# The loads of later stages issued in the first stage's block instead of in the block of constants

**Profile.** How to read it: one execution, slowest core, us unless ns; L and a number is a source line. 1 busy time by engine, 2 the same in 40 slices (tenths; PEclk the granted TensorE clock), 3 DMA queues, 4 the chain that set the end, 5 groups by cost and what they waited for, 6 DMA issues and landing times. The chain is left out here.

```text
span 2254.8 us, 72522 instructions
## 1 busy us (share of the span) xinstructions
PE 1981.2 (88%) x29879; PEld 1473.9 (65%) x29880; DVE 1377.9 (61%) x4046; ACT 872.7 (39%) x1566; POOL 621.7 (28%) x1224
## 2 busy tenths in 40 slices
PE   2888888887999999949799999997888857999977
PEld 1666666665888888738577777776777744455455
DVE  1677777774667666633477777775455535666546
ACT  0444344343444444402234444442455423445422
POOL 1233333333112222220431111111222235555422
PEclk9999999998999999969799999998999977999999
DMA  6000000002000000011100000000000000000000
GB/s 253 1 0 0 0 0 0 0 0 89 2 3 8 6 6 5 8 41 53 29 15 0 0 0 0 0 0 1 1 0 0 0 1 1 0 0 0 1 5 33
DMA packets 21017, 31.72 MB, mean 14 GB/s; under 512 B 3115, under 2 KB 15060, under 8 KB 20424
## 3 DMA queue, kind: packets, MB, share of 16 engines
q1 hardware_dynamic: 18312, 24.22, 3.0%
q0 software_dynamic: 2624, 6.36, 0.9%
HBM read 21.33 MB, written 9.44 MB: 14 GB/s over the span
## 5 line engine op out<-in xcount | busy, mean ns | idle before, releaser
L1090 DVE RECIPROCAL x_rden<-x_den 128x256 f32<-128x256 f32 x64 | 112.2, 1753 | 62.9 <-ACT x_den L1035 60.6
L2094 DVE TENSOR_REDUCE f_q_pad<-f_rows_ps 128x16 f32<-128x2048 f32 x32 | 73.4, 2293 | 75.4 <-PE f_rows_ps L1876 75.4
L1391 POOL TENSOR_TENSOR t_rstd<-t_mv,g_consts 128x1 f32<-128x1 f32 x32 | 33.5, 1048 | 296.6 <-DVE t_mv L1610 296.6
L1797 POOL TENSOR_TENSOR f_gain<-f_gain,g_consts 128x20 f32<-128x20 f32 x32 | 114.1, 3566 | 2.5
L1595 DVE RECIPROCAL t_rden<-t_den 128x256 f32<-128x256 f32 x64 | 111.0, 1735 | 3.7 <-ACT t_den L1557 3.7
L2000 ACT ACTIVATE f_probs<-f_cols_ps 128x1024 f32<-128x1024 f32 x64 | 62.0, 1021 | 81.9 <-PE f_cols_ps L1894 81.9
L2000 ACT ACTIVATE x_probs<-x_cols_ps 77x1024 f32<-77x1024 f32 x64 | 61.8, 1015 | 53.5 <-PE x_cols_ps L1899 53.5
L1550 ACT ACTIVATE t_w_a<-t_score_ps 128x1024 f32<-128x1024 f32 x64 | 65.6, 1025 | 41.5 <-PE t_score_ps L1457 38.5
L1588 DVE SCALAR_TENSOR_TENSOR t_w_a<-t_w_a,g_consts 128x1024 f32<-128x1024 f32 x64 | 77.1, 1205 | 3.4 <-ACT t_w_b L1551 3.4
L530 ACT ACTIVATE a_probs<-a_wide_ps 128x1024 f32<-128x1024 f32 x64 | 62.0, 1021 | 29.4 <-PE a_wide_ps L388 29.4
L2094 DVE TENSOR_REDUCE x_q_pad<-x_rows_ps 128x16 f32<-128x1232 f32 x32 | 46.2, 1443 | 42.7 <-PE x_rows_ps L1876 42.7
(11 more groups left out here) (429 smaller groups left out, 5546.6 us busy)
## 6 DMA issues: line engine op xcount, KB each, us to landing
g_m_w<-in_m_w SPq DMA_DIRECT2D x2, 2048.0 KB, 18.2
expert_slots<-x_zero SPq DMA_DIRECT2D x8, 320.0 KB, 3.3
m_tok<-expert_slots SPq DMA_DIRECT2D x8, 320.0 KB, 3.3
expert_results<-m_res SPq DMA_DIRECT2D x8, 320.0 KB, 2.7
g_x<-in_x SPq DMA_DIRECT2D x4, 512.0 KB, 5.8
out<-g_x SPq DMA_DIRECT2D x8, 256.0 KB, 2.0
g_ctxT<-in_ctxT SPq DMA_DIRECT2D x1, 1232.0 KB, 10.1
g_x_wkv<-in_x_wkv SPq DMA_DIRECT2D x1, 1024.0 KB
```

The lines of the kernel that those rows point to most:

```text
L1090: dve.reciprocal(rden[:, PAIR * u:PAIR * (u + 1), :], den[:, PAIR * u:PAIR * (u + 1), :]).then_inc(inverted[u], 1)
L1797: own(pool.tensor_tensor(gain[:], gain[:], G.c_mhalf[:].broadcast_to([P, QK]), ALU.pow))
L2094: dve.tensor_reduce(q_pad[:, par, :, :, HD].rearrange("p c l -> p l c"), rows_ps[:, :, 0:GROUPS * KEYS].rearrange("p l (c k) -> p l c k", ...
```

**Old kernel.**

| what | us |
|---|---|
| median of 3 runs (lowest, highest) | 2261.24 (2252.52, 2262.06) |
| the profiled execution's own time | 2256.57 |
| its span in the profile | 2254.8 |
| TensorE busy, of the span | 1981.2 (88%) |
| VectorE busy | 1377.9 (61%) |
| ScalarE busy | 872.7 (39%) |
| GpSimd busy | 621.7 (28%) |
| mean granted TensorE clock | 0.956 of full speed |

**Reference program.**

```python
x = _layernorm(x + _L0_attn_ref(x, ...))                      # stage 1: causal attention, compressed + picked + window
x = _layernorm(x + _L0_xattn_ref(x, ctx_1024, mask, ...))     # stage 2: cross attention on a context of 77 tokens
x = _layernorm(x + _L0_ffn_ref(x, Wr, W1, W2))                # 8 experts of 128 x 512
x = _layernorm(x + _L1_attn_ref(x, ...))                      # Taylor attention
x = _layernorm(x + _L1_xattn_ref(x, ctx_1024, ctx_1024, ...))
x = _layernorm(x + _L1_ffn_ref(x, ...))
```

**Modification.** The issues of all groups of weights but "a0" leave the first block and stand in a new SyncE part of the first stage's block. Their order among themselves is the same, and so are their semaphores and the waits of the engines that use them.

```diff
@@ def layer0_attention(nc, G):
         block = stack.enter_context(nc.Block())
+
+        @block.sync
+        def _(sp):
+            for group in WEIGHTS:
+                if group != "a0":
+                    for name in WEIGHTS[group]:
+                        sp.dma_start(G.weights[name][:], G.dram[name]).then_inc(G.loaded[group], 16)
 
         @block.gpsimd
         def _(pool):
@@ def decoder(nc, dram, out, nb):
-            "nb": nb, "dram": dram, "out": out,
+            "nb": nb, "dram": dram, "out": out, "weights": weights,
...
                 for k in range(X_LOADS):
                     sp.dma_start(G.x[:, k * n:(k + 1) * n, :], dram["x"][:, k * n:(k + 1) * n, :]).then_inc(G.loaded["x"], 16)
-                for group in WEIGHTS:
-                    if group != "a0":
-                        for name in WEIGHTS[group]:
-                            sp.dma_start(weights[name][:], dram[name]).then_inc(G.loaded[group], 16)
```

**Effect.** Change in run time: -1.1%.

| what | before | after |
|---|---|---|
| median (lowest, highest), us | 2258.34 (2252.52, 2262.06), 4 runs | 2234.0 (2227.56, 2237.69), 4 runs |
| ratio of the times | | 0.9892, 95% interval 0.987 to 0.9914 |
| the profiled execution's own time, us | 2256.57 | 2227.56 |
| its span, us | 2254.8 | 2225.8 |

The kernel became faster by 24.3 us by these medians (19 to 29 us by the interval of the ratio); the two traces differ by 29.0 us. 2233 us was predicted.

A forecast was written before the change was run, and what follows sets the result against it. The prediction took the stage's start as bound by SyncE's issuing ahead of the first block's barrier: 29.9 us off, less 1 for x and 1 for code fetches, about 28, so 2261.2 - 28 = 2233 us, between 2223 and 2243.

The forecast's parts named there:

- The stage's start is bound by SyncE's issues: First block's end: it ends only when SyncE has issued its last load; moving later issues takes 29.9 us off the front.
- The moved issues are hidden: First stage's block: about 30 us of SyncE issuing stays but is hidden, later weights being unwanted for hundreds of microseconds.
- The first copy of x then waits 0 to 2 us, 1 in the sum: First stage's start: x copy ready at about 11.9 us, x complete perhaps only at 12 to 14; 1 us lost.
- 1 us for the traffic beside the stage and for code fetches: First stage's setup and first turns: code fetches share the DMA engines and may be held up; 1 us allowed, an estimate.
- 14 MB of loads beside the stage: First stage's setup and first turns: 14 MB of loads pass beside them at 408 GB/s with the DMA engines full.
- The sum of 28 us: Whole kernel: 29.9 - 1 - 1 = about 28 us gained, so 2261.2 - 28 = 2233 us.
- The rival: First stage's start: full DMA engines delay code and x until near 37 us; 2262 us; chance of within 0.5% 0.04.

**Why the prediction was right.**

The main cause of the gain is one barrier. The first block of the kernel holds only loads and four casts, and it ends with a barrier that SyncE reaches when it has issued its last load. Before, the 28 loads of later stages were issued there, until 36.78 us, and the first computing stage started at 37.19 us. With these issues in the stage's own block, where SyncE has nothing else to do, the last issue ahead of the barrier ends at 6.88 us and the stage starts at 7.29 us: 29.9 us earlier. The time fell from 2258.34 to 2234.0 us (ratio 0.9892, 0.987 to 0.9914). The prediction was 2233 us in a range of 2223 to 2243.

Point by point:

- *The stage's start is bound by SyncE's issues, and the change takes 29.9 us off it.* Right: 37.19 to 7.29 us. It is shown by dose too. With only the last 13 of the 28 loads moved, the first block's last issue ended at 19.00 us and the stage started at 19.40; the median was 16.0 us below that of before. Landing plays no part: the last load left in that block landed only at 37.2 us, 17.8 us behind the start of the stage.
- *The moved issues are hidden.* Right: SyncE issues until 37.6 us after the change, and the second stage, the first to use these loads, starts at 516.5 us. Even with the loads held back to 109 us the kernel took 2236.96 us, beside 2235.64 with the full change in the same series.
- *The first copy of x then waits 0 to 2 us, 1 in the sum.* Right in size: it waited 1.01 us in one trace of the changed kernel and 1.05 in another. It doesn't come from the loads behind x: in the execution traced with those held back it was 2.08 us.
- *1 us for the traffic beside the stage and for code fetches.* An allowance that the traces bound. The stage took 1.3 us longer than before, 0.3 us of it beyond the wait for x. Over all six traces the stage's length less that wait ran from 505.5 to 508.2 us, and it followed the granted clock and not the traffic: 505.5 and 505.6 us at 0.97 (without and with the loads passing at its start), 507.5 to 508.2 us at 0.96. Among those at 0.96 the two with the full traffic were 0.1 to 0.7 us longer. What of that is code fetches, no run tells apart.
- *14 MB of loads beside the stage.* Misread, without effect on the sum. The 28 moved loads add up to 10.9 MB by their sizes; 14 MB is everything that the first block loaded, with the constants, the first stage's weights and x.
- *The sum of 28 us.* Right: the second stage starts 28.6 us earlier in one trace of the changed kernel and 28.7 in another. That 2233 came within 1 us of the measured 2234.0 is in part luck: it was taken from a median of 2261.24 us of three runs of before, which a fourth run brought to 2258.34. The medians say 24.3 us in the first comparison and 27.0 in the second (2262.6 to 2235.64), with intervals that leave 19 to 34 us open. What separates these figures from 28.6 lies behind the first stage: the stretch from 960 to 2170 us took 1206.35 us in one execution of the changed kernel and 1211.33 in another, with no difference in the code. The time goes with the mean granted clock of an execution, about 1.8 us for 0.001, and at the same clock of 0.956 the changed kernel took 2227.56 us and the one before 2254.48 to 2256.57.
- *The rival: full DMA engines hold up code and x until the loads are through, and nothing is gained.* It failed: the stage's first product started at 7.73 us and its copy of x at 12.95 us, with the DMA engines full (a share of 1.03 from 10 to 20 us, while SyncE went on issuing loads until 37.65 us).

Why did 28 issues take 30 us? The prediction took that length from the rows without asking. Most issues took 0.4 to 1.1 us, but three took 3.97, 3.70 and 5.39 us. With only the two loads of 2 MB issued last instead of in the middle, all in the first block, the longest of these, of a load of 2 KB, fell to 0.43 us, the block ended 8.5 us earlier and the median 8.8 us lower (ratio 0.9971, 0.995 to 0.9991). SyncE is held up in an issue by what it has issued before. Behind the barrier these long issues cost nothing: in the changed kernel that of the 2 KB load took 6.66 us, and no engine waited for it. In the kernel before, the load of 256 KB issued right behind the large ones took 19.7 us to land, and 11.1 us with the large ones behind it. The Trainium skill, "DMA: Bandwidth & Descriptors", section "Queues, rings and completion order", says that each DMA engine consumes the descriptors of one ring in order; by that rule a small load waits for the large ones ahead of it, and the trace of the kernel before agrees: the load landed at 32.1 us (12.38 + 19.7), the second of the large ones at 32.3 (11.9 + 20.4).

**What to carry to other kernels.**

A block that ends in a barrier lasts as long as its slowest engine's program, and for an engine that only issues loads that is the issuing, not the landing: leave ahead of the barrier only the loads that the next stage needs, and issue the rest beside the first computation, on an engine with nothing to do there. Read the length of each issue in the trace: 0.43 us and 5.39 us for the same load means that SyncE is held up by what it issued before, and if all must stand ahead of the barrier, try the largest loads last (8.5 us off the stage's start here). Where the runs spread by as much as the gain, cut both traces at the same events, look at where the changed part ends, and compare whole times only at equal mean granted clock; here the second stage started 28.6 and 28.7 us earlier, where two sets of medians gave 24 and 27 and the whole spans of two traces 29.0 and 23.2.

**What was not expected of the hardware.**

The issue of a load of 2 KB took 5.39 us of SyncE with the two loads of 2 MB issued ahead of it and 0.43 us with them issued behind it. The last of the four loads of x landed after a like time whether 10.9 MB were queued behind it or nothing: the slowest of them took 6.4 and 7.5 us in executions with the traffic, and 7.5 us without. And the same work late in the kernel took between 1206.35 and 1214.70 us in six traces, the mean granted clock of that stretch 0.95 to 0.94; the two near 1206 us are one of the kernel before and one of the changed kernel, the other four run from 1211.33 us.
